# A four-layer graph network on one core: picked tiles go from 2, 2, 2 to 2, 3, 4 in layers 1 to 3, with the node rows split behind the node network

## The chip, the cores and the metric

The kernel runs on one core of a Trainium2 chip. The metric is device microseconds (us) of one execution. Three runs took 8842.29 us in the median (8841.51 to 8842.94). Engines: TensorE (PE, its weight loads PEld), VectorE (DVE), ScalarE (ACT), GpSimd (POOL), and SyncE (SP), which here only issues DMAs. 16 DMA engines move data.

## What is computed

A graph network over N = 5000 nodes and E = 165,000 edges sorted by destination, with rows of D = 64 numbers. After an encoder, each of L = 4 layers does this with its node rows h (in layers 1 to 3 the result is added to x):

```python
m = relu(h[src] + ea) + EPS            # a gather per edge, and an edge feature
logits = m * t
e = exp(logits - segment_max(logits, dst)[dst])
agg = segment_sum(m * e / segment_sum(e, dst)[dst], dst)
h = relu(layernorm((agg + h) @ W1 + b1)) @ W2 + b2
x = x + h;  h = relu(layernorm(x))     # rows of the next layer
```

Then a second graph layer: messages feat[dst] * edge_weight, summed by src. Nothing of that last stage changes.

## The kernel before, in words

**Windows.** A layer's edges are worked in 52 full windows of 2 x 1536 edges (two halves of the edge list, 64 partitions each; W = 1536, K = 12 tiles of 128 edges per half) and 4 half windows. A window's logits stand with the channels on the partitions, so VectorE can scan along the edges: `window` (L1138) does two max scans (L1143, L1144), the difference (L1149), waits for ScalarE's exponential, and does two sum scans (L1155, L1159), with small copies of carries between (L1148, L1151, L1162, L1163) and a copy of the window's index list after the next (L1136, the semaphore idx_ok).

**Gathers.** GpSimd fetches h[src]: 24 indirect DMAs per window (L813), each 128 rows of 64 float32, 32 KB, into one of two buffers xg. PE adds them onto the edge features in PSUM (L888), ScalarE makes logits of them (L1016, L1020).

**Picked tiles.** In layers 1 to 3 HOT = 2 of the 24 gathers per window are replaced. A tile `hot[n]` of 0 and 1 in fp8 (128 partitions by 40 x 128; 125 partitions are used) tells which of the 5000 nodes each of 128 edges has as its source; PE multiplies it with the node rows `hb`, kept as three bf16 parts (`select`, L902, 40 matmuls per tile), ScalarE copies the result to `hx` (L1051), and PE adds it in (L880). The tiles do not depend on the layer: VectorE makes them in layer 0 (`make_hot`, L1174, from a row of indices loaded into `hot_src`), SP stores them to `hot_tab` in DRAM (`keep_hot`, L720), and in layers 1 to 3 loads each back for each window into its only buffer (`load_hot`, L715), once the last pick from it has ended (hot_ps). `select` waits for each tile on a semaphore of its own.

**SP's order.** All of these DMAs are issued by SP, in program order, on one queue. Per window of the loop (`layer`, from L741): features of the window after the next (L648, in layer 0 the edge attributes), its penalties `rp` (L637, written as [2 halves, 64 rows, 1537] with rows repeated, after max_ok and l_ok), its tiles (L715), the store of `sums` (L692, after back_sb), the clear of `run_head` (L697), and in layer 0 the tile stores with the index rows for later windows.

```python
sp.dma_start(rp[b][:, :], pen_v[:, bass.ds(w * W, W + 1)].unsqueeze(1).broadcast_to([2, D, W + 1]))
sp.dma_start(hot_words[n][0:PN, :], hot_tab[n][w])          # PN = 125
```

**PE's order** per window: `forward` of window w + 1 (adds rows), `back` of window w (turns the sums, L918; ScalarE empties them, L1035), `select` of window w + 2.

**The node network** stands between two layers: GpSimd gathers the sums of 40 groups of nodes (L838), and ten chunks go through PE, ScalarE and VectorE in a pipeline written out step by step. SP stores each chunk's new rows to `h_tab` (L700); the next layer's gathers wait for all (tab_out). For the picks of the next layer each step also splits the rows into `hb`: ScalarE writes the first part (L1116), VectorE the rest (L1310 to L1312).

Of the kernel before, what the change touches and what calls it, by code (L numbers as in the profile page):

```python
# [23 lines left out]
F32 = mybir.dt.float32  # L24
# [43 lines left out]
HOT = [0, 2, 2, 2]  # L68
MADE_IN = [0, 0]
# [18 lines left out]
def gnn(nc, x, src, dst, edge_attr, edge_weight, encW, encb, eencW, eencb, W1, b1, lnG, lnB, W2, b2,  # L88
# [18 lines left out]
    with ExitStack() as whole:  # L107
        def sb(name, shape, dt=F32, ctx=whole):
            return ctx.enter_context(nc.sbuf_tensor(name, shape, dt))[tuple([slice(None)] * len(shape))]

        def sem(name):
            return whole.enter_context(nc.semaphore(name))
# [372 lines left out]
        with ExitStack() as c:  # L485
            xg.append(sb("xg1", [P, K, 2, D], F32, c))
            ea = [sb(f"ea{i}", [P, 2, K, D], F32, c) for i in range(2)]
            at = [sb(f"at{i}", [P, NG, GC], F32, c) for i in range(2)]
# [9 lines left out]
            den = [sb(f"den{i}", [P, W], F32, c) for i in range(2)]  # L498
            num = [sb(f"num{i}", [P, W], F32, c) for i in range(2)]
# [35 lines left out]
            hot_cols = sb("hot_cols", [ROWS, max(1, *ROUNDS), P], F32, c)  # L535
# [7 lines left out]
            hot = [sb(f"hot{n}", [P, NT, P], F8, c) for n in range(NHOT)]  # L543
            hot_words = [x.rearrange("p t e -> p (t e)").bitcast(I32) for x in hot]
            hot_srcB = [[sb(f"hot_src{n}_{i}", [P, P], F32, c) for i in range(2)] for n in range(NHOT)]
            hx = [sb(f"hx{i}", [P, max(1, *ROUNDS), 3, 2, D], BF16, c) for i in range(2)]
            h_rest = sb("h_rest", [P, MT, D], F32, c)
# [26 lines left out]
            hot_out, hot_in = ([sem(f"{name}{n}") for n in range(NHOT)] for name in ("hot_out", "hot_in"))  # L574
# [5 lines left out]
            FULL_PAIRS = FULLW // 2  # L580
            def xg_window(l, gr):
                return 16 * (2 * GT - (HOT[l] if gr == NG - 1 else 0))
# [13 lines left out]
            def hot_uses(l, n, w):  # L596
                return FULLW * sum(HOT[m] > n for m in range(l)) + w
# [20 lines left out]
            with nc.Block() as block:  # L618
                @block.sync
                def _(sp):  # L620
# [88 lines left out]
                    def load_hot(l, w):  # L709
                        for n in range(HOT[l]):  # L710
                            if isinstance(w, int) and w == 0:
                                sp.wait_ge(hot_out[n], 16 * FULLW + 16)
                            if not (isinstance(w, int) and w == 0):
                                sp.wait_ge(hot_ps, ps_count(l, w - 1, n))
                            sp.dma_start(hot_words[n][0:PN, :], hot_tab[n][w]).then_inc(hot_in[n], 16)  # L715

                    def keep_hot(l, w, b, more):
                        for j, n in enumerate(made(l)):
                            sp.wait_ge(hot_made, made_count(l, w, j))
                            sp.dma_start(hot_tab[n][w], hot_words[n][0:PN, :]).then_inc(hot_out[n], 16)  # L720
                            if more:
                                load_columns(n, w + 2, b)

                    sp.sem_inc(tab_out, 16)
                    for n in range(NHOT):
                        sp.sem_inc(hot_out[n], 16)
# [118 lines left out]
                def _(pe):  # L845
# [48 lines left out]
                    def select(g, w, l, b):  # L894
                        for n in range(HOT[l]):
                            pe.wait_ge(hot_in[n], 16 * hot_uses(l, n, w) + 16)
                            if n % 2 == 0 and not isinstance(w, int):
                                pe.wait_ge(back_sb, BU * (g - 2) + BU - 1 + n // 2 + BS0)
                            pe.sem_inc(load_go, 1)
                            picked = ps[6 + (b + n // 2) % 2][:, 0:6 * D].rearrange("e (s h d) -> e s h d", s=3, h=2)  # L900
                            for t_ in range(NT):
                                ins = pe.matmul(picked[:, :, n % 2, :], hot[n][0:PN, t_, :], hb[0:PN, t_, :, :],  # L902
                                                start=t_ == 0, stop=t_ == NT - 1, skip_group_check=True)
                            ins.then_inc(hot_ps, 1)
# [17 lines left out]
                    def layer(l):  # L922
                        g0 = l * LW
                        if HOT[l]:
                            pe.wait_ge(hb_ok, MC * l)
# [57 lines left out]
                def _(a):  # L983
# [69 lines left out]
                    def layer(l):  # L1053
# [31 lines left out]
                        for k in range(MC + 3):  # L1085
# [27 lines left out]
                            if k > 2:  # L1113
                                cs = slice((k - 3) * MT, (k - 2) * MT)
                                a.wait_ge(ha_ok, base + k - 2 + 1)
                                a.activation(hb[:, cs, 0, :], h_cur[:, cs, :], ACT.Relu)  # L1116
                                a.activation(h_cur[:, cs, :], h_cur[:, cs, :], ACT.Relu).then_inc(h_ok, 1)

# [4 lines left out]
                def _(v):  # L1123
# [9 lines left out]
                    STEPS = 6  # L1133
# [4 lines left out]
                    def window(g, w, i, l, b, width=W):  # L1138
                        link = Chain(v, dve_step, g * STEPS)
                        v.wait_ge(l_ok, g + 1 + L0)  # L1140
                        if width == W:
                            next_lists(w + 2, b)
                        link(v.tensor_tensor_scan(rx[:, 0:width], rp[b][:, 0:width], zl[:, 0:width], carry[:, 0:1], ALU.min, ALU.max))  # L1143
                        v.tensor_tensor_scan(segmax[:, 0:width][:, ::-1], rp[b][:, 1:width + 1][:, ::-1], rx[:, 0:width][:, ::-1], -BIG,  # L1144
                                             ALU.min, ALU.max).then_inc(max_ok, 1)
                        v.wait_ge(max_ok, g + 1 + M0)
                        v.tensor_scalar(step[:, :], segmax[:, 0:1], carry[:, 0:1], 0.0, ALU.subtract, ALU.max)
                        v.tensor_copy(wmax[:, w:w + 1] if isinstance(w, int) else wmax[:, bass.ds(w, 1)], segmax[:, 0:1])  # L1148
                        v.tensor_tensor(rx[:, 0:width], segmax[:, 0:width], zl[:, 0:width], ALU.subtract).then_inc(diff_ok, 1)  # L1149
                        v.wait_ge(diff_ok, g + 1 + D0)  # L1150
                        link(v.tensor_copy(carry[:, 0:1], segmax[:, width - 1:width]))  # L1151
                        v.wait_ge(ex_ok, g + 1)
                        link(v.tensor_scalar(start2[:, :], carry[:, 1:3], step[:, :], None, ALU.mult))  # L1153
                        v.wait_ge(back_ps, BU * (g - 1) + BP0)
                        v.tensor_tensor_scan(den[b][:, 0:width], keep[b][:, 0:width], rx[:, 0:width], start2[:, 0:1],  # L1155
                                             ALU.mult, ALU.add).then_inc(den_ok, 1)
                        link(v.scalar_tensor_tensor(out=rx[:, 0:width], in0=u[b][:, 0:width], scalar=EPS, in1=rx[:, 0:width],
                                                    op0=ALU.add, op1=ALU.mult))
                        v.tensor_tensor_scan(num[b][:, 0:width], keep[b][:, 0:width], rx[:, 0:width], start2[:, 1:2],  # L1159
                                             ALU.mult, ALU.add).then_inc(sums_ok, 1)  # L1160
                        v.wait_ge(sums_ok, g + 1 + S0)
                        link(v.tensor_copy(carry[:, 1:2], den[b][:, width - 1:width]))  # L1162
                        link(v.tensor_copy(carry[:, 2:3], num[b][:, width - 1:width]))  # L1163

                    def make_hot(g, w, i, l, b):
                        link = Chain(v, list_step, LIST_STEPS + MADE_BEFORE[l] + w)
                        if made(l):
                            v.wait_ge(out_lists, 16 * 6)
                            link(v.tensor_copy(rx[:, 0:NT], code[:, :]))  # L1169
                        for n in made(l):  # L1170
                            v.wait_ge(hot_src_in[b], src_count(l, i))
                            v.wait_ge(hot_out[n], 16 * w + 16)
                            v.sem_inc(gather_go, 1)
# [56 lines left out]
                    SPLIT = [l + 1 < L and HOT[l + 1] > 0 for l in range(L)]  # L1230
                    PER_LAYER = [9 + MC * (6 if SPLIT[l] else 4) for l in range(L)]
# [7 lines left out]
                    for l in range(L):  # L1239
# [45 lines left out]
                        for k in range(MC + 4 if SPLIT[l] else MC + 3):  # L1285
# [21 lines left out]
                            if k > 3 and SPLIT[l]:  # L1307
                                cs = slice((k - 4) * MT, (k - 3) * MT)
                                v.wait_ge(h_ok, base + k - 3)
                                link(v.tensor_tensor(h_rest[:, :, :], h_cur[:, cs, :], hb[:, cs, 0, :], ALU.subtract))  # L1310
                                link(v.tensor_copy(hb[:, cs, 1, :], h_rest[:, :, :]))
                                v.tensor_tensor(hb[:, cs, 2, :], h_rest[:, :, :], hb[:, cs, 1, :], ALU.subtract).then_inc(hb_ok, 1)  # L1312
                            if 2 < k < MC + 3:
# [3 lines left out]
                                for j in range(MT):  # L1317
# [6 lines left out]
                                                ncur[:, 1:2, :].broadcast_to([P, MT, D]), ALU.add).then_inc(ha_ok, 1)  # L1324
                        assert link.n == PER_LAYER[l], link.n
# [478 lines left out]
```

## Time and profile before

| | |
|---|---|
| median of three runs | 8842.29 us |
| the profiled execution | 8840.06 us |
| its span, first to last instruction | 8838.3 us |
| busy: PE, DVE, ACT, POOL | 5279.9, 6573.7, 3371.6, 6519.2 us |
| layer 0, layers 1 to 3, last stage (from the timeline, about) | 0.12 to 1.99 ms, 1.99 to 6.82 ms, 6.82 to 8.84 ms |

The profile is of one execution. A group of instructions reads: line, engine, operation, out<-in, count, busy time, mean ns of one, and the idle time of that engine just before them with what ended it. "SPq" is a DMA issue by SP: its length is the issue and not the transfer. The timeline merges instructions of a line that follow each other; in brackets is the idle time before them.

### The profile page before, as it was taken

The page shows a single profiled execution, that of the slowest core. Times are in us where ns is not written, and L with a number is a line of the kernel's source. Part 1 is how long each engine was busy: PE and PEld are TensorE (multiplying, and loading weights), DVE is VectorE, ACT ScalarE, POOL GpSimd, SP SyncE. Part 2 cuts the span into 40 slices and gives each one's busy share as a digit, 9 for nine tenths or more (in the row PEclk, how much of TensorE's full clock was granted, in tenths as well). Part 3 has the DMA queues.
Part 4 walks back from the last instruction along what each step waited for, and adds up shares of the span by engine and source line. Part 5 has one row for each costly group of instructions (what it writes and reads, how often), then busy time and mean ns, then how long its engine had stood idle before and what let it go on. Part 6 is the DMA issues. An engine that isn't in the chain of part 4 may idle for free. (4 is left out here: it accounts for less than half of the span.)

```text
span 8838.3 us, 108305 instructions
## 1 busy us (share of the span) xinstructions
PE 5279.9 (60%) x31762; PEld 3942.8 (45%) x31762; DVE 6573.7 (74%) x8324; ACT 3371.6 (38%) x4956; POOL 6519.2 (74%) x6157
## 2 busy tenths in 40 slices
PE   2544445455555554555555555555555788888886
PEld 1333333344444443444444444444444444444443
DVE  5999999975666666666666656666666888999886
ACT  1444444444444444444444444444445111111110
POOL 5777777747777776677777757777775788888887
PEclk6666666676766666766666666766666899999998
DMA  5555555535555555355555535555553555556554
GB/s 164 186 186 183 188 188 188 187 121 157 179 179 179 179 179 151 115 178 179 179 179 179 174 100 179 179 179 179 179 179 117 99 101 99 94 101 99 94 101 77
DMA packets 839892, 1354.59 MB, mean 153 GB/s; under 512 B 499870, under 2 KB 555900, under 8 KB 838154
## 3 DMA queue, kind: packets, MB, share of 16 engines
q1 hardware_dynamic: 523256, 1135.94, 36.8%
q0 software_dynamic: 312640, 214.30, 18.2%
q10 hardware_dynamic: 3916, 3.40, 0.2%
q8 instruction: 36, 0.59, 0.0%
q14 instruction: 44, 0.36, 0.0%
HBM read 806.66 MB, written 546.46 MB: 153 GB/s over the span
## 5 line engine op out<-in xcount | busy, mean ns | idle before, releaser
L813 POOL DMA_INDIRECT xg<-h_tab,idx x4656 | 4461.6, 958 | 1638.1 <-issue 1408.3
L1482 POOL DMA_INDIRECT acc<-vm,tgt x1026 | 1603.6, 1563 | 335.4 <-issue 293.1
L888 PE MATMUL zl<-ident,xg 128*128 128x128 f32 x2436 | 509.8, 349 | 1689.6 <-DMA xg<-h_tab,idx 1518.9
L1016 ACT ACTIVATE u<-zl,attrB 128x512 f32<-128x512 f32 (+1 forms) x672 | 723.5, 1116 | 1419.3 <-PE zl L888 1419.1
L902 PE MATMUL turn<-hb,hot 125*128 125x192 bf16 x12480 | 1142.1, 255 | 84.1 <-DMA hot<-hot_tab 78.5
L902 PEld LDWEIGHTS turn<-hb,hot 125*128 125x128 fp8e4 x12480 | 1087.4, 102 | 150.3 <-issue 140.8
L888 PEld LDWEIGHTS zl<-ident,xg 128*128 128x128 f32 x2436 | 333.8, 173 | 1839.2 <-DMA xg<-h_tab,idx 1590.9
L1136 DVE COPY idx<-idx_full 128x24 int32 x208 | 41.6, 200 | 1342.2 <-ACT zl L1020 1321.6
L918 PE MATMUL turn<-ident,den 128*128 128x128 f32 x2592 | 622.3, 404 | 554.1 <-ACT st_all L1035 531.9
L1035 ACT ACTIVATE st_all<-turn 128x512 f32<-128x512 f32 (+1 forms) x1344 | 752.4, 577 | 364.7 <-PE turn L918 362.5
L1555 PE MATMUL zl<-spreadz,lo_hot 128*128 128x512 f32 x1620 | 765.6, 609 | 93.1 <-DVE spreadz L1731 93.1
L1731 DVE TENSOR_TENSOR spreadz<-turn,hi_hot 128x2560 f32<-128x2560 f32 x270 | 762.5, 2824 | 50.9 <-PE rx L1555 9.4
L918 PEld LDWEIGHTS turn<-ident,den 128*128 128x128 f32 x2592 | 496.0, 225 | 633.6 <-ACT st_all L1035 610.3
L1143 DVE TENSOR_TENSOR_SCAN rx<-rp,carry,zl 128x1536 f32<-128x1536 bf16 (+1 forms) x224 | 740.3, 3305 | 34.2 <-ACT zl L1020 33.4
L1155 DVE TENSOR_TENSOR_SCAN den<-keep,start,rx 128x1536 f32<-128x1536 bf16 (+1 forms) x224 | 738.8, 3298 | 28.6 <-DVE start L1153 4.1
L1159 DVE TENSOR_TENSOR_SCAN num<-keep,start,rx 128x1536 f32<-128x1536 bf16 (+1 forms) x224 | 738.8, 3298 | 7.8
L1144 DVE TENSOR_TENSOR_SCAN segmax<-rp,rx 128x1536 f32<-128x1536 bf16 (+1 forms) x224 | 725.5, 3239 | 7.6
L862 PE MATMUL turn<-ident,ea 128*64 128x128 f32 x2592 | 295.3, 414 | 673.2 <-ACT at L1007 607.7
L918 PE MATMUL turn<-ident,num 128*128 128x128 f32 x2592 | 619.7, 420 | 6.8 <-DVE num L1159 5.8
L1174 DVE TENSOR_TENSOR hot<-rx,hot_src 128x5120 fp8e4<-128x5120 f32 x104 | 566.2, 5486 | 16.4 <-DVE rx L1169 16.4
L862 PEld LDWEIGHTS turn<-ident,ea 128*64 128x64 f32 x2592 | 252.1, 219 | 716.0 <-ACT at L1007 628.8
L1042 ACT ACTIVATE step<-step 128x1 f32<-128x1 f32 x224 | 45.4, 203 | 1312.5 <-DVE rx L1149 1312.5
(275 smaller groups left out, 8476.1 us busy)
## 6 DMA issues: line engine op xcount, KB each, us to landing
sums<-st_all SPq DMA_DIRECT2D x208, 1536.0 KB
hot<-hot_tab SPq DMA_DIRECT2D x312, 625.0 KB
ea<-feat SPq DMA_DIRECT2D x158, 768.0 KB
srcB<-src_flat SPq DMA_DIRECT2D x108, 768.0 KB
rp<-run_pen SPq DMA_DIRECT2D x210, 384.2 KB
xg<-h_tab,idx POOLq DMA_INDIRECT x4656
hot_tab<-hot SPq DMA_DIRECT2D x104, 625.0 KB
run_head<-zeros SPq DMA_DIRECT2D x216, 192.0 KB
```

The lines of the kernel that those rows point to most:

```text
L813: g_.indirect_dma_start(xg[b][:, k, h, :], None, h_tab[:, :], bass.IndirectOffsetOnAxis(ap=idx[b][:, h, k:k + 1] if small is None else idx ...
L888: ins = pe.matmul(ps[gr][rows, (k - gr * gt) * P:(k - gr * gt + 1) * P], xg[b][:, k, halves[0]:halves[-1] + 1, :].rearrange("p h d -> p (h ...
L902: ins = pe.matmul(picked[:, :, n % 2, :], hot[n][0:PN, t_, :], hb[0:PN, t_, :, :], start=t_ == 0, stop=t_ == NT - 1, skip_group_check=True)
L918: ins = pe.transpose(ps[6 + (b + r) % 2][:, j * P:(j + 1) * P], sum_v[:, gr * gt + j, :], ident[:, :])
L1035: a.activation(st[b].rearrange("p h k c -> p k h c")[:, gr * gt:(gr + 1) * gt, :, s_ * D:(s_ + 1) * D], ps[6 + (b + r) % 2][:, 0:gt * P].r ...
L1143: link(v.tensor_tensor_scan(rx[:, 0:width], rp[b][:, 0:width], zl[:, 0:width], carry[:, 0:1], ALU.min, ALU.max))
L1144: v.tensor_tensor_scan(segmax[:, 0:width][:, ::-1], rp[b][:, 1:width + 1][:, ::-1], rx[:, 0:width][:, ::-1], -BIG, ALU.min, ALU.max).then_ ...
L1155: v.tensor_tensor_scan(den[b][:, 0:width], keep[b][:, 0:width], rx[:, 0:width], start2[:, 0:1], ALU.mult, ALU.add).then_inc(den_ok, 1)
L1159: v.tensor_tensor_scan(num[b][:, 0:width], keep[b][:, 0:width], rx[:, 0:width], start2[:, 1:2], ALU.mult, ALU.add).then_inc(sums_ok, 1)
L1482: g_.indirect_dma_start(acc[i][:, :], bass.IndirectOffsetOnAxis(ap=tgt[b][:, t_:t_ + 1], axis=0), vm[b][:, t_, :], None, compute_op=ALU.ad ...
L1555: ins = pe.matmul(bank[:, :], lo_hot[b][:, n, :], z[:, part * 512:(part + 1) * 512], start=False, stop=True, skip_group_check=True)
L1731: v.tensor_tensor(spreadz[(XT * b + n) % 2][:, :, :], rows_bank[2][:, at_:at_ + D].unsqueeze(1).broadcast_to([P, NT, D]), hi_hot[b][:, n, ...
```

## The change

- HOT becomes [0, 2, 3, 4]: layer 2 picks three tiles per window and gathers 21, layer 3 picks four and gathers 20. MADE_IN becomes [0, 0, 1, 2]: the third tile is made and stored in layer 1, the fourth in layer 2. Their buffers lie where layer 0 had its turned features `at`, so VectorE waits once per window for feat_out.
- `hot_in` and `hot_out` become one semaphore each: the first pick of a window waits for all of its tiles, and the making of a tile for all earlier stores.
- The split into `hb` leaves the steps of the node network and follows it, in two pieces, through free PSUM banks.
- VectorE: in layer 0 the copy of the index list stands behind the difference, as does the wmax copy in every layer; the two copies of the sums' carries become one.

```diff
-HOT = [0, 2, 2, 2]
-MADE_IN = [0, 0]
+HOT = [0, 2, 3, 4]
+MADE_IN = [0, 0, 1, 2]
...
-            at = [sb(f"at{i}", [P, NG, GC], F32, c) for i in range(2)]
+            with ExitStack() as first_layer:
+                at = [sb(f"at{i}", [P, NG, GC], F32, first_layer) for i in range(2)]
+            hot_later = [sb(f"hot{n}", [P, NT, P], F8, c) for n in range(2, 4)]
...
-            den = [sb(f"den{i}", [P, W], F32, c) for i in range(2)]
-            num = [sb(f"num{i}", [P, W], F32, c) for i in range(2)]
+            sums2 = [sb(f"sums2_{i}", [P, 2, W], F32, c) for i in range(2)]
+            den, num = ([x[:, n, :] for x in sums2] for n in range(2))
...
+            def out_count(l, w):
+                return 16 + 16 * (FULLW * sum(len(made(m)) for m in range(l)) + len(made(l)) * w)
+
+            def in_count(l, w):
+                return 16 * (FULLW * sum(HOT[0:l]) + HOT[l] * (w + 1))
...
                     def load_hot(l, w):
                         for n in range(HOT[l]):
-                            if isinstance(w, int) and w == 0:
-                                sp.wait_ge(hot_out[n], 16 * FULLW + 16)
+                            if isinstance(w, int) and w == 0 and n == 0:
+                                sp.wait_ge(hot_out, out_count(l, 0))
                             if not (isinstance(w, int) and w == 0):
                                 sp.wait_ge(hot_ps, ps_count(l, w - 1, n))
-                            sp.dma_start(hot_words[n][0:PN, :], hot_tab[n][w]).then_inc(hot_in[n], 16)
+                            sp.dma_start(hot_words[n][0:PN, :], hot_tab[n][w]).then_inc(hot_in, 16)
...
                         for n in range(HOT[l]):
-                            pe.wait_ge(hot_in[n], 16 * hot_uses(l, n, w) + 16)
+                            if n == 0:
+                                pe.wait_ge(hot_in, in_count(l, w))
+                                pe.sem_inc(load_go, 1)
                             if n % 2 == 0 and not isinstance(w, int):
                                 pe.wait_ge(back_sb, BU * (g - 2) + BU - 1 + n // 2 + BS0)
-                            pe.sem_inc(load_go, 1)
+                                pe.sem_inc(load_go, 1)
...
-                                a.activation(hb[:, cs, 0, :], h_cur[:, cs, :], ACT.Relu)
                                 a.activation(h_cur[:, cs, :], h_cur[:, cs, :], ACT.Relu).then_inc(h_ok, 1)
+                        if SPLIT[l]:
+                            a.wait_ge(h_ok, base + MC)
+                            for bank, ts_ in SPLIT_ROOMS:
+                                a.activation(bank, h_cur[:, ts_, :], ACT.Copy)
+                                a.activation(hb[:, ts_, 0, :], h_cur[:, ts_, :], ACT.Copy).then_inc(split_ok, 1)
...
                         v.wait_ge(l_ok, g + 1 + L0)
-                        if width == W:
+                        if width == W and l:
                             next_lists(w + 2, b)
...
+                        v.tensor_tensor(rx[:, 0:width], segmax[:, 0:width], zl[:, 0:width], ALU.subtract).then_inc(diff_ok, 1)
+                        if width == W and not l:
+                            next_lists(w + 2, b)
                         v.tensor_copy(wmax[:, w:w + 1] if isinstance(w, int) else wmax[:, bass.ds(w, 1)], segmax[:, 0:1])
-                        v.tensor_tensor(rx[:, 0:width], segmax[:, 0:width], zl[:, 0:width], ALU.subtract).then_inc(diff_ok, 1)
...
-                        link(v.tensor_copy(carry[:, 1:2], den[b][:, width - 1:width]))
-                        link(v.tensor_copy(carry[:, 2:3], num[b][:, width - 1:width]))
+                        link(v.tensor_copy(carry[:, 1:3], sums2[b][:, :, width - 1]))
...
                             v.wait_ge(out_lists, 16 * 6)
+                            if l:
+                                for half in range(2):
+                                    v.wait_ge(feat_out[half], 16 * PAIRS + FT0)
+                                    v.sem_inc(gather_go, 1)
                             link(v.tensor_copy(rx[:, 0:NT], code[:, :]))
+                            v.wait_ge(hot_src_in[b], src_count(l, i))
+                            v.sem_inc(gather_go, 1)
+                            v.wait_ge(hot_out, out_count(l, w))
+                            v.sem_inc(gather_go, 1)
                         for n in made(l):
-                            v.wait_ge(hot_src_in[b], src_count(l, i))
-                            v.wait_ge(hot_out[n], 16 * w + 16)
-                            v.sem_inc(gather_go, 1)
...
-                            if k > 3 and SPLIT[l]:
-                                cs = slice((k - 4) * MT, (k - 3) * MT)
-                                v.wait_ge(h_ok, base + k - 3)
-                                link(v.tensor_tensor(h_rest[:, :, :], h_cur[:, cs, :], hb[:, cs, 0, :], ALU.subtract))
-                                link(v.tensor_copy(hb[:, cs, 1, :], h_rest[:, :, :]))
-                                v.tensor_tensor(hb[:, cs, 2, :], h_rest[:, :, :], hb[:, cs, 1, :], ALU.subtract).then_inc(hb_ok, 1)
...
+                        for n, (bank, ts_) in enumerate(SPLIT_ROOMS if SPLIT[l] else []):
+                            v.wait_ge(split_ok, 2 * l + n + 1)
+                            link(v.tensor_tensor(bank, bank, hb[:, ts_, 0, :], ALU.subtract))
+                            link(v.tensor_copy(hb[:, ts_, 1, :], bank))
+                            v.tensor_tensor(hb[:, ts_, 2, :], bank, hb[:, ts_, 1, :], ALU.subtract).then_inc(hb_ok, 1)
```

## Rows read from the trace of the kernel before

**Rows 1.** Groups of instructions, 3700 to 4900 us, in layer 2.

```profile
L813 POOL DMA_INDIRECT xg<-h_tab,idx x953 | 910.4, 955 | 290.3 <-issue 289.3 <-PE zl L888 0.9
L902 PE MATMUL turn<-hb,hot 125*128 125x192 bf16 x3514 | 320.3, 255 | 6.4 <-DMA hot<-hot_tab 5.1 <-ACT st_all L1035 0.5
...
L1136 DVE COPY idx<-idx_full 128x24 int32 x43 | 9.2, 215 | 340.8 <-ACT zl L1020 340.8
```

**Rows 2.** The page's DMA issues: engine, count, KB each.

```profile
sums<-st_all SPq DMA_DIRECT2D x208, 1536.0 KB
hot<-hot_tab SPq DMA_DIRECT2D x312, 625.0 KB
ea<-feat SPq DMA_DIRECT2D x158, 768.0 KB
...
rp<-run_pen SPq DMA_DIRECT2D x210, 384.2 KB
...
hot_tab<-hot SPq DMA_DIRECT2D x104, 625.0 KB
run_head<-zeros SPq DMA_DIRECT2D x216, 192.0 KB
...
hot_src<-hot_src SPq DMA_DIRECT2D x104, 64.0 KB
```

**Rows 3.** The page's 40 slices of the span: busy share of the DMA engines.

```profile
DMA  5555555535555555355555535555553555556554
```

**Rows 4.** Stretches: start:end, length, busy per engine, PEclk, DMA share, GB/s.

```profile
1988.00:1991.00 3.00, 0.00 (x0) 0.00 (x0) 2.36 (x3) 0.57 (x1) 2.65 (x1) 0.50 0.31 116
...
2013.00:2020.00 7.00, 2.21 (x16) 1.56 (x15) 0.00 (x0) 1.27 (x2) 5.43 (x6) 0.50 0.16 28
4200.00:4203.00 3.00, 3.00 (x40) 3.00 (x38) 2.52 (x5) 0.56 (x2) 2.37 (x3) 1.00 1.04 403
...
4220.00:4226.00 6.00, 4.81 (x24) 4.11 (x25) 5.17 (x3) 4.02 (x7) 4.62 (x5) 0.50 0.26 76
...
1040.20:1041.80 1.60, 0.91 (x9) 0.81 (x10) 1.60 (x1) 0.60 (x1) 1.29 (x2) 0.50 0.12 23
```

**Rows 5.** SP's timeline: the start of layer 1, and one window of it.

```profile
1985.99 0.76 SPq L715 DMA_DIRECT2D hot<-hot_tab  x2
...
3168.06 0.44 SPq L692 DMA_DIRECT2D sums<-st_all  x1
3168.69 0.37 SPq L697 DMA_DIRECT2D run_head<-zeros  x1
3169.34 0.87 SPq L648 DMA_DIRECT2D ea<-feat  x1
3170.57 0.82 SPq L637 DMA_DIRECT2D rp<-run_pen  x1
3171.69 5.54 SPq L715 DMA_DIRECT2D hot<-hot_tab  x2
```

**Rows 6.** VectorE's timeline, one window of layer 0.

```profile
1000.48 0.15 DVE L1163 COPY carry<-num 128x1 f32<-128x1 f32 x1
...
1001.12 10.89 DVE L1174 TENSOR_TENSOR hot<-rx,hot_src 128x5120 fp8e4<-128x5120 f32 x2 [0.25 <-DVE rx L1169]
1012.57 0.18 DVE L1136 COPY idx<-idx_full 128x24 int32 x1 [0.55 <-DVE hot L1174]
...
1019.62 0.14 DVE L1148 COPY wmax<-segmax 128x1 f32 x1
...
1023.04 0.43 DVE L1153 TENSOR_SCALAR start<-carry,step 128x2 f32<-128x2 f32 x1 [1.42 <-ACT rx L1043]
...
1044.29 0.18 DVE L1136 COPY idx<-idx_full 128x24 int32 x1 [0.26 <-DVE hot L1174]
```

**Rows 7.** SP's timeline in the node networks of layer 0 and of layer 3.

```profile
1935.73 50.22 SPq L700 DMA_DIRECT2D h_tab<-h_cur  x10
...
6775.94 39.18 SPq L700 DMA_DIRECT2D h_tab<-h_cur  x10
```

More of the change, by code:

```diff
@@ L487, in gnn @@
             ea = [sb(f"ea{i}", [P, 2, K, D], F32, c) for i in range(2)]
-            at = [sb(f"at{i}", [P, NG, GC], F32, c) for i in range(2)]
+            with ExitStack() as first_layer:
+                at = [sb(f"at{i}", [P, NG, GC], F32, first_layer) for i in range(2)]
+            hot_later = [sb(f"hot{n}", [P, NT, P], F8, c) for n in range(2, 4)]
+            src_later = [[sb(f"hot_src{n}_{i}", [P, P], F32, c) for i in range(2)] for n in range(2, 4)]
             turned = [e.rearrange("p h k d -> p (h k d)").rearrange("p (g c) -> p g c", c=GC) for e in ea]
@@ L534, in gnn @@
             src_t = node_room[0:ROWS, 0:W]
-            hot_cols = sb("hot_cols", [ROWS, max(1, *ROUNDS), P], F32, c)
+            hot_cols = sqjunk.rearrange("p t d -> p (t d)").bitcast(F32).rearrange("p (r e) -> p r e", e=P)[0:ROWS, 0:max(ROUNDS), :]
             with ExitStack() as lists_room:
@@ L542, in gnn @@
             hb = sb("hb", [P, NT, 3, D], BF16, c)
-            hot = [sb(f"hot{n}", [P, NT, P], F8, c) for n in range(NHOT)]
+            hot = [sb(f"hot{n}", [P, NT, P], F8, c) for n in range(2)] + hot_later
             hot_words = [x.rearrange("p t e -> p (t e)").bitcast(I32) for x in hot]
-            hot_srcB = [[sb(f"hot_src{n}_{i}", [P, P], F32, c) for i in range(2)] for n in range(NHOT)]
+            hot_srcB = [[sb(f"hot_src{n}_{i}", [P, P], F32, c) for i in range(2)] for n in range(2)] + src_later
             hx = [sb(f"hx{i}", [P, max(1, *ROUNDS), 3, 2, D], BF16, c) for i in range(2)]
-            h_rest = sb("h_rest", [P, MT, D], F32, c)
             off_t = x_acc.rearrange("p t d -> p (t d)")[0:ROWS, 0:W]
@@ L573, in gnn @@
             hot_src_in = [sem(f"hot_src_in{i}") for i in range(2)]
-            hot_out, hot_in = ([sem(f"{name}{n}") for n in range(NHOT)] for name in ("hot_out", "hot_in"))
+            hot_out, hot_in, split_ok = sem("hot_out"), sem("hot_in"), sem("split_ok")
             LAST_LISTS = sum(E - h * HALF - FULLW * W - s * W // 2 > 0 for s in range(LAST) for h in range(2))
@@ L580, in gnn @@
             FULL_PAIRS = FULLW // 2
+            SPLIT = [l + 1 < L and HOT[l + 1] > 0 for l in range(L)]
+            SPLIT_ROOMS = [(rx.rearrange("p (t d) -> p t d", d=D), slice(0, W // D)),
+                           (turn.rearrange("p (t d) -> p t d", d=D), slice(W // D, NT))]
             def xg_window(l, gr):
@@ L594, in made @@
                 return [n for n in range(NHOT) if MADE_IN[n] == l]
-            def hot_uses(l, n, w):
-                return FULLW * sum(HOT[m] > n for m in range(l)) + w
+            def out_count(l, w):
+                return 16 + 16 * (FULLW * sum(len(made(m)) for m in range(l)) + len(made(l)) * w)
+            def in_count(l, w):
+                return 16 * (FULLW * sum(HOT[0:l]) + HOT[l] * (w + 1))
             def made_count(l, w, j):
@@ L719, in keep_hot @@
                             sp.wait_ge(hot_made, made_count(l, w, j))
-                            sp.dma_start(hot_tab[n][w], hot_words[n][0:PN, :]).then_inc(hot_out[n], 16)
+                            sp.dma_start(hot_tab[n][w], hot_words[n][0:PN, :]).then_inc(hot_out, 16)
                             if more:
@@ L724, in _ @@
                     sp.sem_inc(tab_out, 16)
-                    for n in range(NHOT):
-                        sp.sem_inc(hot_out[n], 16)
+                    sp.sem_inc(hot_out, 16)
                     load(0, 0, 0, True)
@@ L924, in layer @@
                         if HOT[l]:
-                            pe.wait_ge(hb_ok, MC * l)
+                            pe.wait_ge(hb_ok, 2 * l)
                         select(g0, 0, l, 0)
@@ L1132, in _ @@
                     v.sem_inc(diff_ok, D0)
-                    STEPS = 6
+                    STEPS = 5
                     def next_lists(w, b):
@@ L1229, in _ @@
                     assert link.n == LIST_STEPS, link.n
-                    SPLIT = [l + 1 < L and HOT[l + 1] > 0 for l in range(L)]
-                    PER_LAYER = [9 + MC * (6 if SPLIT[l] else 4) for l in range(L)]
+                    PER_LAYER = [9 + MC * 4 + (4 if SPLIT[l] else 0) for l in range(L)]
                     v.wait_ge(pads_ok, 5)
@@ L1284, in _ @@
                         v.wait_ge(out_lists, 16 * 6)
-                        for k in range(MC + 4 if SPLIT[l] else MC + 3):
+                        for k in range(MC + 3):
                             if k < MC:
@@ L1306, in _ @@
                                                 yinv.unsqueeze(2).broadcast_to([P, MT, D2]), ALU.mult).then_inc(y_ok, 1)
-                            if k > 3 and SPLIT[l]:
-                                cs = slice((k - 4) * MT, (k - 3) * MT)
-                                v.wait_ge(h_ok, base + k - 3)
-                                link(v.tensor_tensor(h_rest[:, :, :], h_cur[:, cs, :], hb[:, cs, 0, :], ALU.subtract))
-                                link(v.tensor_copy(hb[:, cs, 1, :], h_rest[:, :, :]))
-                                v.tensor_tensor(hb[:, cs, 2, :], h_rest[:, :, :], hb[:, cs, 1, :], ALU.subtract).then_inc(hb_ok, 1)
-                            if 2 < k < MC + 3:
+                            if k > 2:
                                 cs = slice((k - 3) * MT, (k - 2) * MT)
```

## The prediction

> **What bounds the kernel now.** I read the groups of one stretch of layer 2 first. GpSimd's gathers stand back to back there: busy and idle time together are 1.26 us per gather, and nearly all the idle time is issue, so a window of 22 gathers takes 27.7 us [rows 1]. VectorE waits 340.8 us in 43 windows, 7.9 us each, for ScalarE's logits [rows 1]. By these rows fewer gathers shorten a window, and a tile more to make fits VectorE's slack.
>
> Then I read what the transfers do, since a picked tile trades a 32 KB gather for a 625 KB load [rows 2]. The page's slices show the 16 DMA engines half busy [rows 3], but a slice is 221 us long. Short stretches tell more [rows 4]. In the burst that opens a window all 16 are busy and 403 GB/s move, 25.2 GB/s per engine. At the start of layer 1, with two tile loads just issued [rows 5] and hardly a gather yet, 0.31 of the engines are busy, which is 5 of 16, at 116 GB/s: a tile load runs on five engines, and two loads issued together do not spread further. Gathers alone take 0.16 and 28 GB/s. In the last 6 us before a window's next burst 0.26 and 76 GB/s remain: 48 GB/s over the gathers, what two engines carry. So two engines work on when the other fourteen are done, up to the next burst. In layer 0, by contrast, the rate falls to 23 GB/s, gathers alone, before the burst: there that queue runs empty.
>
> Which two follows from the work. SP issues, per window, the store of sums, the clear, the features, the penalties and two tiles [rows 5]. The penalties are written as a leading 2 (halves) by 64 rows. If they run on two engines, and those are among the tiles' five, each of these two has per window, at 25.2 GB/s: store, clear and features (2,496 KB over 16) 6.3 us; penalties (384.2 KB over 2) 7.8 us; two tiles (625 KB over 5 each) 2 x 5.1 us; 22 gathers (32 KB over 16) 1.8 us [rows 2]. Sum 26.1 us of 27.7. The last stretch says that the gap is smaller still: I take **27.4 us**, nearer the end that was measured. PE's waits for the tiles, 5.1 us in the stretch [rows 1], agree that tiles now land just in time.
>
> The Trainium skill (DMA: Bandwidth & Descriptors, "Why a DMA increments its semaphore by 16 and not by 1") says that a DMA from such a queue goes over the largest number of engines up to 16 that divides the slowest dimension of both its sides, the lowest-numbered ones: 5 for 125 partitions, 2 for a leading 2. The 0.31 agrees for the tiles; that the penalties share two of the five is borne out by the 48 GB/s alone. If they lay apart, the sum would be that of the second rival.
>
> **The change part by part.** The window's length becomes the largest of GpSimd's, VectorE's and these two engines' work.
>
> *Layer 1* gathers as before (27.7 us), but makes and stores tile 2 and loads its columns: one more 625 KB on the five engines, 5.1 us, and 64 KB over 16, 0.2 us. 27.4 + 5.3 = 32.7 us, +5.0. VectorE's own work would be layer 0's window, 31.7 us, less one tile of two that take 10.9 us: 26.3 us [rows 6], so it hides.
>
> *Layer 2* drops one gather (GpSimd 26.5 us), loads three tiles and stores tile 3: 27.4 + 2 x 5.1 + 0.2 - 0.1 = 37.7 us, +10.0.
>
> *Layer 3* drops two gathers (GpSimd 25.2 us) and loads four tiles: 27.4 + 10.2 - 0.2 = 37.4 us, +9.7. PE picks two tiles more, 2 x 3.65 us (320.3 us for 3,514 matmuls, 40 per tile [rows 1]); in a window of 37 us they hide.
>
> Is the queue always fed? A pick now waits for all tiles of its window at once, and each tile's next load waits for its pick. While picks run (4 x 3.65 = 14.6 us), the two engines have the store, clear, features and penalties of 14.1 us ahead of the first tile, so they do not run dry. New waits on SP (hot_made before the tile's store) stand behind the store of sums; VectorE's tile is done by then. VectorE's new wait for the tile's earlier store holds up only the next tile, in a window that has 6 us to spare. The waits on feat_out are long met, and cost VectorE two semaphore updates.
>
> 50 windows of 52 a layer load their tiles inside the loop: 50 x (5.0 + 10.0 + 9.7) = **+1235 us**.
>
> *VectorE copies.* In layer 0 VectorE sets the pace: a window is 31.7 us against 24 gathers at 1.26, 30.2 [rows 6]. The list copy (0.18) and the wmax copy (0.14) move into the wait of 1.42 us for ScalarE, and one carry copy (0.15) goes. At most 0.47 us a window; as starts overlap by up to half, I take 0.3: 52 x 0.3 = **-16 us** (0 to -24). The lists come some 9 us later to GpSimd, which needs them a window ahead: free, as its 30.2 us fit. In the other layers copies do not matter.
>
> *Node rows split behind the node network.* In layer 0 ten stores of node rows take 50.2 us, in layer 3, which splits nothing, 39.2 us [rows 7]. The tail before the gathers shortens by 11 us in each of layers 0 to 2: **-33 us**. The split itself (four ScalarE and six VectorE instructions over 2,560 elements) is not in this trace in that form. It runs beside the first window's 22 gathers, so it costs 0 if those cover it and at most the 11 us if it holds up the first window; I take 0, because 22 x 1.26 us is more than twice that.
>
> *Layer starts.* The first pick of layer 3 waits for four tiles in place of one, 15 us later, partly under the gathers: 0 to +10, taken **+8 us**. One semaphore in place of several and the shared room cost nothing: they add no instruction to a window.
>
> Sum: 8840.1 (the profiled execution, 2.2 us under the median) + 1235 - 16 - 33 + 8 = **10,034 us**, say 10,035.
>
> Bounds: with 26.1 us as the two engines' work now the excess is 3.7 + 8.6 + 8.4 = 20.7 us in 50 windows, 1035 us; less 57 for the gains, 9818. With 27.7 us and a tile at the 116 GB/s of the row (5.5 us) it is 5.7 + 11.1 + 10.8 = 27.6 us in 52 windows, 1435 us: with 10 for starts and no gains 10,285.
>
> **The rivals.** *The transfers have room* (faster, 0.12). The page's DMA row at half busy speaks for it, and GpSimd's lack of waits [rows 1, 3]. Then the layers follow GpSimd: 52 x 1.26 = 66 us in layer 2 and 131 in layer 3, with 16 and 33 from the copies and the node network: 8840 - 246 = 8594. It decides at the point where the two engines' work with four tiles is below 25.2 us, which needs 27 us today to be under 15. The 76 GB/s before each burst speak against it. The Trainium skill, on the same page ("Where 436 GB/s comes from"), gives 435 GB/s as the ceiling of all sixteen together; by that rule alone the 6 MB of a layer 3 window take 14 us, and this rival would hold. The burst's 403 agrees with the ceiling; the 76 shows that it is not what ends a window.
>
> *Penalties and tiles lie on different engines* (0.03). The tiles' five then have 18.3 us today: layer 1 stays under 27.7; layer 2 comes to 28.6 (+0.9) and layer 3 to 28.3 (+0.6): +75 - 41, about 8875, around no change. But then nothing would run on two engines up to the next burst.
>
> *The loop of picks and loads opens* (0.04): if the store, features and penalties are not queued when the tiles land, the two engines wait for a pick, 3.65 us, in each of 150 windows: +550, 10,580.
>
> **How the numbers follow.** My case has 0.81. It alone gives 9818 to 10,285; I reach a little lower, to 9700, for windows in which a part of the added load still finds gaps. A measurement of this kernel can tell about 0.2%, 18 us, from no change. Faster 0.12 (the first rival); within 0.2% 0.02 (part of the second); slower 0.86.
>
> **What would show it.** Right: in layers 1, 2 and 3 windows of 32 to 33, 37 to 38 and 37 us; PE's picks waiting for the tiles in nearly every window; GpSimd waiting for PE's groups, which it hardly does now; 76 GB/s for more than half of a window; no wait of VectorE worth naming on tile stores. Layer 0 shorter by 16 us and the tail before each layer's first gather by 11. Wrong: gathers still back to back at 1.26 us in layer 3, or a rate that falls to that of gathers alone before a burst there.

## The result and the profile after

The changed kernel takes **9916.3 us** (median of 8 runs, 9899.2 to 9929.1) against 8841.9 us (8 runs, 8836.2 to 8846.4): a ratio of 1.1216, 95% interval 1.1204 to 1.1229. The profiled execution took 9914.3 us with a span of 9912.5, against 8840.1 and 8838.3 before: 1074.2 us of span to account for.

Where they lie is read from one instruction that stands once in each window, VectorE's first scan. These rows give its first and last start in layers 0, 1, 2 and 3; the kernel before:

```profile
L1143 DVE TENSOR_TENSOR_SCAN rx<-rp,carry,zl x56: 1820/3415/3417, 186.3 to 1882.7; 128x1536 f32<-128x1536 bf16 x52, 128x768 f32<-128x768 bf16 x4
L1143 DVE TENSOR_TENSOR_SCAN rx<-rp,carry,zl x56: 1821/3416/3453, 2023.0 to 3496.9; 128x1536 f32<-128x1536 bf16 x52, 128x768 f32<-128x768 bf16 x4
L1143 DVE TENSOR_TENSOR_SCAN rx<-rp,carry,zl x56: 1820/3416/3521, 3635.8 to 5109.7; 128x1536 f32<-128x1536 bf16 x52, 128x768 f32<-128x768 bf16 x4
L1143 DVE TENSOR_TENSOR_SCAN rx<-rp,carry,zl x56: 1820/3416/3458, 5249.0 to 6722.9; 128x1536 f32<-128x1536 bf16 x52, 128x768 f32<-128x768 bf16 x4
```

and the changed kernel:

```profile
L1157 DVE TENSOR_TENSOR_SCAN rx<-rp,carry,zl x56: 1820/3422/3423, 186.4 to 1865.8; 128x1536 f32<-128x1536 bf16 x52, 128x768 f32<-128x768 bf16 x4
L1157 DVE TENSOR_TENSOR_SCAN rx<-rp,carry,zl x56: 1821/3415/3418, 1995.1 to 3677.5; 128x1536 f32<-128x1536 bf16 x52, 128x768 f32<-128x768 bf16 x4
L1157 DVE TENSOR_TENSOR_SCAN rx<-rp,carry,zl x56: 1820/3415/3417, 3807.6 to 5708.8; 128x1536 f32<-128x1536 bf16 x52, 128x768 f32<-128x768 bf16 x4
L1157 DVE TENSOR_TENSOR_SCAN rx<-rp,carry,zl x56: 1821/3415/3417, 5845.0 to 7798.1; 128x1536 f32<-128x1536 bf16 x52, 128x768 f32<-128x768 bf16 x4
```

Subtract first from last: the layers took 1696.4, 1473.9, 1473.9 and 1473.9 us, and now 1679.4, 1682.4, 1901.2 and 1953.1. That is -17.0, +208.5, +427.3 and +479.2. The gaps between layers shrank from 140.3, 138.9 and 139.3 us to 129.3, 130.1 and 136.2. Before, three layers were equal to 0.1 us, as one engine's pace makes them; now each has a pace of its own. The mean window (from scan to scan, windows 2 to 50) is 31.4, 32.0, 36.5 and 37.5 us, after 31.8, 27.7, 27.7 and 27.7.

The groups that answer to [rows 1], for layer 2 of the changed kernel, 4100 to 5500 us:

```profile
L821 POOL DMA_INDIRECT xg<-h_tab,idx x807 | 770.2, 954 | 625.9 <-DVE idx L1150 391.5 <-issue 234.4
L912 PE MATMUL turn<-hb,hot 125*128 125x192 bf16 x4680 | 472.7, 272 | 527.8 <-DMA hot<-hot_tab 527.8
L1194 DVE TENSOR_TENSOR hot<-rx,hot_src 128x5120 fp8e4<-128x5120 f32 x39 | 214.2, 5491 | 271.0 <-DMA hot_tab<-hot 271.0
```

A gather still costs 0.95 us and 0.3 of issue, but GpSimd now stands 391.5 us for the lists, which VectorE copies only behind ScalarE's logits, and those need PE's picks. PE's own wait at the head of this chain is 527.8 us for the tiles, 13.5 us in each of 39 windows and all of its idle time in that group; it was 5.1 us in 44 windows. VectorE's 271.0 us for the tile stores is new too.

What the DMA engines do in one window of layer 3 (6515 to 6552 us, 40 slices of 0.93 us; busy tenths of the 16 engines, then GB/s, then the two kinds of queue):

```profile
DMA  5999979994222312232554853332333333333434
GB/s 218 414 411 409 374 219 333 420 341 127 80 76 79 85 40 79 79 84 64 123 148 142 159 144 134 135 127 122 138 127 133 127 127 133 133 127 127 151 134 157
...
q1 hardware_dynamic: 1231, 5.62, 39.8%
q0 software_dynamic: 640, 0.66, 9.6%
```

The window has three parts: a burst of 8 us at up to 420 GB/s; some 9 us near 80 GB/s; then 127 GB/s with 3 tenths of the engines up to the next burst. The first part is everybody's, the second that of two engines, the third that of five, and there is no fourth. SP's queue alone (q1: packets, MB, share of the 16 engines), in the second part (6525 to 6530 us) and in the third (6543 to 6551 us), shows the two counts, 1.9 and 5.1 engines:

```profile
q1 hardware_dynamic: 63, 0.22, 11.9%
...
q1 hardware_dynamic: 209, 1.04, 31.9%
```

Over the windows of layer 3 the packets in the trace leave this queue empty for 0.1 us of 37.5, and in layers 1 and 2 for less. SP's timeline of the same stretch says what the engines carry:

```profile
6514.75 0.43 SPq L701 DMA_DIRECT2D sums<-st_all  x1
6515.39 0.37 SPq L706 DMA_DIRECT2D run_head<-zeros  x1
6516.35 0.67 SPq L657 DMA_DIRECT2D ea<-feat  x1
6517.37 0.80 SPq L646 DMA_DIRECT2D rp<-run_pen  x1
6530.67 10.01 SPq L724 DMA_DIRECT2D hot<-hot_tab  x4
...
6552.15 0.44 SPq L701 DMA_DIRECT2D sums<-st_all  x1
```

The four tiles are issued from 6530.67 on, and four, then five engines move them until about 6552. The two engines with penalties are not in step, though. Sorted by size (a tile's row has 5120 bytes, a penalty row 3074), the packets in the trace show one engine with tiles of the window before until 6523, 8 us after the store of sums was issued, and with its penalties only from 6530 on, about when the other engine's end. PE's picks begin when that last engine has delivered:

```profile
6524.49 15.73 PE L912 MATMUL turn<-hb,hot 125*128 125x192 bf16 x158 [10.55 <-DMA hot<-hot_tab]
```

On average over the span the DMA engines are still half busy, in slices of mostly 4 or 5 tenths, nearly as in [rows 3]: the mean hardly moved while the bound did.

The gains that were forecast are there. VectorE's copies of the list and of wmax in layer 0 now stand just ahead of its wait for ScalarE; in [rows 6] they stood apart from it:

```profile
1011.84 0.17 DVE L1150 COPY idx<-idx_full 128x24 int32 x1
1011.92 0.15 DVE L1165 COPY wmax<-segmax 128x1 f32 x1
1011.99 0.14 DVE L1167 COPY carry<-segmax 128x1 f32<-128x1 f32 x1
1013.54 0.38 DVE L1169 TENSOR_SCALAR start<-carry,step 128x2 f32<-128x2 f32 x1 [1.41 <-ACT rx L1053]
```

And the ten stores of node rows in layer 0 take 38.7 us instead of the 50.2 of [rows 7]; the first gather of layer 1 follows (SP's timeline, then GpSimd's):

```profile
1918.24 38.72 SPq L709 DMA_DIRECT2D h_tab<-h_cur  x10
...
1959.31 0.95 POOL L821 DMA_INDIRECT xg<-h_tab,idx  x1 [25.90 <-DMA h_tab<-h_cur]
```

### The profile page after: what moved, and what is told of

The parts are those of the page before. It is cut to its first block and busy times, and to the rows that moved or that the text cites. A ratio compares the mean times of both kernels' runs of the same rounds, so it can differ in the third digit from the quotient of the medians.

```text
span 9912.5 us, 123584 instructions
## 1 busy us (share of the span) xinstructions
PE 5745.5 (58%) x38470; PEld 4503.3 (45%) x38470; DVE 7140.0 (72%) x8237; ACT 3352.3 (34%) x5032; POOL 6365.2 (64%) x6001
## 5 line engine op out<-in xcount | busy, mean ns | idle before, releaser
L821 POOL DMA_INDIRECT xg<-h_tab,idx x4500 | 4310.6, 958 | 2771.1 <-DVE idx L1150 1366.6
L912 PE MATMUL turn<-hb,hot 125*128 125x192 bf16 x18720 | 1890.5, 272 | 1924.8 <-DMA hot<-hot_tab 1924.8
L912 PEld LDWEIGHTS turn<-hb,hot 125*128 125x128 fp8e4 x18720 | 1814.8, 109 | 2023.1 <-issue 1978.1
L928 PE MATMUL turn<-ident,sums 128*128 128x128 f32 x5184 | 1094.0, 384 | 933.1 <-ACT st_all L1045 893.7
L1194 DVE TENSOR_TENSOR hot<-rx,hot_src 128x5120 fp8e4<-128x5120 f32 x208 | 1137.3, 5488 | 638.9 <-DMA hot_tab<-hot 613.6
L928 PEld LDWEIGHTS turn<-ident,sums 128*128 128x128 f32 x5184 | 896.2, 222 | 1076.2 <-ACT st_all L1045 995.7
L1061 ACT ACTIVATE hx<-turn 128x384 bf16<-128x384 f32 (+1 forms) x260 | 119.1, 458 | 2513.0 <-PE turn L912 2512.9
L1171 DVE TENSOR_TENSOR_SCAN sums<-keep,start,rx 128x1536 f32<-128x1536 bf16 (+1 forms) x224 | 738.9, 3299 | 30.0 <-DVE start L1169 0.2
L1175 DVE TENSOR_TENSOR_SCAN sums<-keep,start,rx 128x1536 f32<-128x1536 bf16 (+1 forms) x224 | 738.8, 3298 | 7.8
L1573 PE MATMUL rx<-spreadz,lo_hot 128*128 128x512 f32 x1080 | 507.5, 592 | 0.0
L1573 PEld LDWEIGHTS zl<-spreadz,lo_hot 128*128 128x128 f32 x1620 | 295.5, 196 | 406.7 <-issue 269.4
```

The source lines that it names most:

```text
L821: g_.indirect_dma_start(xg[b][:, k, h, :], None, h_tab[:, :], bass.IndirectOffsetOnAxis(ap=idx[b][:, h, k:k + 1] if small is None else idx ...
L928: ins = pe.transpose(ps[6 + (b + r) % 2][:, j * P:(j + 1) * P], sum_v[:, gr * gt + j, :], ident[:, :])
L1194: v.tensor_tensor(hot[n][:, :, :], rx[:, 0:NT].unsqueeze(2).broadcast_to([P, NT, P]), hot_srcB[n][b].unsqueeze(1).broadcast_to([P, NT, P]) ...
L1573: ins = pe.matmul(bank[:, :], lo_hot[b][:, n, :], z[:, part * 512:(part + 1) * 512], start=False, stop=True, skip_group_check=True)
```

## Experiments

The theory: a tile load (125 partitions) runs on five DMA engines and the penalties (a leading 2) on two of those five, and the work of these two engines is the window. Its rivals: five engines are too few whatever the penalties do; the wait for all tiles at once holds PE; the rest of the change costs something.

**Tiles on all engines.** The tiles' DRAM table gets 128 rows, and the tile is stored and loaded whole (the three rows more are not used):

```
-    hot_tab = [dram(f"hot_tab{n}", [FULLW, PN, NT * P // 4], I32) ...
+    hot_tab = [dram(f"hot_tab{n}", [FULLW, P, NT * P // 4], I32) ...
-    sp.dma_start(hot_words[n][0:PN, :], hot_tab[n][w]).then_inc(hot_in, 16)
+    sp.dma_start(hot_words[n][:, :], hot_tab[n][w]).then_inc(hot_in, 16)
...
-    sp.dma_start(hot_tab[n][w], hot_words[n][0:PN, :]).then_inc(hot_out, 16)
+    sp.dma_start(hot_tab[n][w], hot_words[n][:, :]).then_inc(hot_out, 16)
```

> The changed kernel with the tiles' table 128 rows wide instead of 125, so that loads and stores of tiles move 640 KB each (15 KB more) but can be cut over all 16 DMA engines. Theory (two DMA engines hold the penalties and a fifth of every tile, and their work is the window): that work falls to 20.9, 22.4 and 22.3 us in layers 1 to 3 (6.3 + 7.8 + 1.8, and 1.6 per tile), below GpSimd's 27.7, 26.5 and 25.2 us, so windows of 27.7, 26.5 and 25.2 to 26.5 us and a time of 8580 to 8680 us, faster than the kernel before. Rival 1 (the bytes of the tiles as such, or the waits on them): nothing falls, 9880 to 9960 us. Rival 2 (the single wait for all tiles of a window): about 9900 us less what the quicker landing gives, above 9500 us.

Measured: 8740.0 us (8734.8 to 8740.8), ratio to the kernel before 0.9881 (0.9866 to 0.9896). Three rows more a tile, 2.4% more bytes, take 1176 us away. The Trainium skill (DMA: Bandwidth & Descriptors, "Why a DMA increments its semaphore by 16 and not by 1") has 16 engines for a 128-partition tile; that the tiles' cost goes agrees.

It is 60 us over what was expected. Windows of layers 1 and 2 are GpSimd's (27.7 and 26.7 us), but those of layer 3 take 27.9 instead of 25.2, by turns some 25 and some 31 us. Its groups, 5300 to 6300 us, in layer 3:

```profile
L821 POOL DMA_INDIRECT xg<-h_tab,idx x721 | 688.2, 955 | 312.5 <-issue 212.8 <-DVE idx L1150 99.7
L912 PE MATMUL turn<-hb,hot 125*128 125x192 bf16 x5720 | 523.6, 258 | 90.5 <-DMA hot<-hot_tab 89.0 <-ACT st_all L1045 1.4
```

Tiles still land late in part of the windows. SP's timeline there (penalties, then the four tiles, of two windows in a row):

```profile
5631.83 0.79 SPq L646 DMA_DIRECT2D rp<-run_pen  x1
5632.92 9.83 SPq L724 DMA_DIRECT2D hot<-hot_tab  x4
...
5656.15 0.59 SPq L646 DMA_DIRECT2D rp<-run_pen  x1
5664.40 10.08 SPq L724 DMA_DIRECT2D hot<-hot_tab  x4
```

In one window the tiles are issued right behind the penalties, in the next 8 us later. A candidate: the penalties, still on two engines, stand ahead of the tiles there. The run with both edits, below, bears on it.

**Penalties on all engines.** Each half gets its own DMA, to 64 partitions; the tiles stay on five:

```
-    sp.dma_start(rp[b][:, :], pen_v[:, bass.ds(w * W, W + 1)].unsqueeze(1)
-                 .broadcast_to([2, D, W + 1])).then_inc(rp_in[b], 16)
+    for h in range(2):
+        sp.dma_start(rp[b][h * D:(h + 1) * D, :], run_pen[bass.ds(h * HALF + w * W, W + 1)]
+                     .partition_broadcast(D)).then_inc(rp_in[b], 16)
```

> The changed kernel with the penalties loaded by two DMAs of 64 rows each, in place of one with a leading 2; tiles as they are, on five engines. Theory: the two engines lose 7.8 us and get 1.0 us back, so windows of 27.7 (GpSimd), 29.7 and 30.7 us in layers 1 to 3 where the changed kernel has 32.0, 36.5 and 37.5; time 8980 to 9120 us. Rival 1 (the tiles alone, on their five engines, are the limit and the penalties run elsewhere): 9880 to 9960 us. Rival 2 (the single wait): 9880 to 9960 us.

Measured: 9086.5 us (one run), inside what was expected; windows 27.7, 30.6 and 30.7 us in layers 1 to 3. Taking 7.8 us of penalties off two of the five engines takes 5.9 us off layer 2's window and 6.8 off layer 3's. So the penalties are on engines that carry tiles, and these two are the last ones. Five engines with four tiles and no penalties are still too few: 30.7 us against GpSimd's 25.2.

**Only two tiles picked.** Everything of the change but the tiles: HOT and MADE_IN as before.

```
-HOT = [0, 2, 3, 4]
-MADE_IN = [0, 0, 1, 2]
+HOT = [0, 2, 2, 2]
+MADE_IN = [0, 0]
```

> The changed kernel with 2, 2, 2 picked tiles, all made in layer 0, as before: everything else of the change stays (split behind the node network, fewer copies, one semaphore for all tiles of a window). Theory: windows of 27.7 us in layers 1 to 3, 31.4 in layer 0, and the node networks' tails 11 us shorter: 8785 to 8810 us, 0.4 to 0.6% faster than before. Rival (the single wait for all tiles costs by itself, because the second tile lands 5 us after the first and the first pick now waits for it): windows of layers 1 to 3 longer by up to 5 us, 8850 to 9500 us.

Measured: 8792.7 us (8791.8 to 8795.5) beside 8845.5 for the kernel before on the same chip, ratio 0.9943 (0.9929 to 0.9956). Copies, node rows and shared rooms are worth 53 us together, and windows of layers 1 to 3 are at 27.7 us, although the first pick waits for both tiles here too. The whole loss is the tiles'.

**Each pick waits for its own tile.** One semaphore for each tile's loads in place of one for all (four finished ones are used again, from the counts IN0 that they end on):

```
-            hot_out, hot_in, split_ok = sem("hot_out"), sem("hot_in"), sem("split_ok")
+            hot_out, split_ok = sem("hot_out"), sem("split_ok")
+            hot_in, IN0 = (in_dst, out_dst, out_pen, out_h), (48, 32, 32, 16 * NC_CHUNK)
-    if n == 0:
-        pe.wait_ge(hot_in, in_count(l, w))
-        pe.sem_inc(load_go, 1)
+    pe.wait_ge(hot_in[n], IN0[n] + 16 * (FULLW * sum(HOT[m] > n for m in range(l)) + w + 1))
+    pe.sem_inc(load_go, 1)
```

> The changed kernel with a semaphore per tile for the loads, so that each pick waits for its own tile alone, as before the change. Theory (the two engines' work is the window, whatever waits for it): 9890 to 9940 us, no change. Rival (the single wait delays the first pick, and with it every later load): at least 150 us less, below 9770 us.

Measured: 9958.9 us (one run), no gain at all, and 19 us above what was expected. The wait for all tiles at once costs nothing that this run shows, so that rival falls: windows are 32.3, 37.5 and 37.3 us, and SP's queue is still empty for only 0.1 us of each. What PE waits for is the work in that queue, and an earlier start of a pick leaves that work as it is.

**Both transfers on all engines.** The first two edits together:

> The changed kernel with both: tiles 128 rows wide and penalties by two DMAs of 64 rows. With the tiles alone on 16 engines layer 3 still has windows of 27.9 us, alternately short and long, and picks that wait for tiles. Theory (the two engines with the penalties are again just late there: store, clear, features, penalties and four tiles behind each other are 6.3 + 7.8 + 6.4 + 1.8 = 22.3 us from the store of sums on, with the landing close to GpSimd's 25.2): with the penalties spread that is 15.5 us, and layer 3 comes to GpSimd's 25.2 us or a little above, at most 26.5 (PE's and ScalarE's loop with four picks); layers 1 and 2 stay at 27.7 and 26.5. Time 8600 to 8680 us. Rival (the loop from a pick over the next load to the next pick, or PE's loop, is what layer 3 waits for): layer 3 stays at 27.5 us or more, 8720 to 8750 us.

Measured: **8602.6 us** (8597.0 to 8604.1, 5 runs), ratio 0.9730 (0.9716 to 0.9743): faster than both kernels, and inside what was expected. Layer 3's groups, 5300 to 6300 us:

```profile
L822 POOL DMA_INDIRECT xg<-h_tab,idx x794 | 758.9, 956 | 241.9 <-issue 230.7 <-PE zl L897 11.3
L913 PE MATMUL turn<-hb,hot 125*128 125x192 bf16 x6362 | 547.7, 250 | 1.1 <-ACT st_all L1046 0.8
```

Gathers stand back to back again, with little but issue between them (11.3 us are waits for PE), and no pick waits for a tile. One window of it, 5620 to 5645 us, in 40 slices of 0.63 us:

```profile
DMA  2010201123998989799998999989999899999802
GB/s 49 3 39 13 43 10 33 20 39 112 374 433 354 462 324 367 196 183 284 433 442 331 290 192 239 218 261 390 402 380 405 339 393 413 369 405 369 292 13 53
```

Beside the row of the changed kernel above, this is the whole case: the same four tiles, and 6 us of hardly any transfers stand ahead of each burst. Windows are 27.8, 26.5 and 25.2 us in layers 1 to 3, GpSimd's 22, 21 and 20 gathers by 1.26 us. Layer 3's 25.2 in place of 27.9 also bears out the candidate of the first run: there, the penalties were still in the tiles' way.

**The kernel before, with either edit.** If the two engines stood just under GpSimd's window there, freeing them changes nothing in the time, and the rate before a burst falls to that of gathers.

> The kernel before, with its tiles 128 rows wide, on 16 engines. Theory (before the change GpSimd's gathers set the window, the two engines were only just below): no change, 8825 to 8855 us; but the two engines' queue runs empty before each burst, so the last 6 us before a burst fall from 76 GB/s to the gathers' 28. Rival (the two engines already set the pace before): windows shorter than 27.7 us, over 20 us faster.

> The kernel before, with its penalties by two DMAs of 64 rows. Theory: no change, 8825 to 8855 us, and the stretch at 76 GB/s (two engines beside the gathers) is gone, since it was the penalties that put two of the tiles' five engines behind. Rival (the penalties run on other engines than the tiles): the stretch at 76 GB/s is gone too, but the tiles land as late after the burst as before.

Measured: 8842.5 us with 128-row tiles (ratio 1.0003, 0.9993 to 1.0012) and 8844.0 us with two penalty transfers (one run). Both are the time of before. The stretch ahead of a burst in layer 2, which had 0.26 and 76 GB/s in [rows 4], with the tiles spread:

```profile
4250.00:4255.00 5.00, 4.30 (x20) 3.63 (x21) 4.66 (x3) 3.38 (x7) 3.82 (x4) 0.50 0.15 27
```

and with the penalties spread:

```profile
4250.00:4254.50 4.50, 3.97 (x21) 3.45 (x22) 4.47 (x3) 3.10 (x6) 3.45 (x4) 0.60 0.15 29
```

Either edit empties the stretch. With either, the last packet of a window's tiles ends 21 us after the burst begins, by the packets in the traces; before it was 29 us. So the rival on record with the penalties' run, tiles that land as late as before, falls too. The two engines that worked on in the stretch carried both transfers, and before the change they hid under GpSimd with next to no margin: SP's queue was empty for 0.1 to 0.2 us of a window, and with either edit it is for 6.4 to 6.5.

## Why the prediction was right, and where its sizes were off

**The bound.** Right: the two shared DMA engines became the window in layers 1 to 3. PE's waits for tiles, 527.8 us in layer 2's stretch, are the sign that was named, and the two spreading edits, alone and together, show the cause. The first rival (transfers have room) fails in the changed kernel, but its price was sound: it gave 8594 us for layers that follow GpSimd, and the run with both transfers spread is that kernel, at 8602.6. The second rival (different engines) falls by the two runs on the kernel before and the one with the penalties spread. The third (the loop of picks and loads opens) was priced at 10,580 us; nothing near it came, and separate waits change the windows little. Whether the long windows in layer 3 of the first run are such a loop is not shown.

**The tiles' term** was mis-sized: +1235 was forecast, and the layers give 208.5 + 427.3 + 479.2 = +1115. By layer, +250, +500 and +485 were forecast. Layer 3, which only loads tiles, has the window that was forecast, 37.5 us against 37.4. Layers 1 and 2, which also store a tile, have 32.0 and 36.5 against 32.7 and 37.7, and this is some 95 of the 120 us. So the step that failed is the price of a window with a tile store in it, 5.3 us for the store and its columns; from the same 27.4 us, the windows give 4.6 in layer 1 and 4.1 in layer 2. The value of 27.4 us for before, taken by the stretch at 76 GB/s instead of the sum, 26.1, fits layer 3, and the queue that is empty for only 0.1 to 0.2 us of a window before bears it out; from 26.1, layer 3 would have come to 36.1.

Why a window with a store is shorter stays open. Added up from the durations of the queue's packets in the trace of after, each of the two engines has 21 us of tiles (four of 25 rows, 0.21 us a row), 8.3 of penalties (64 rows, 0.13 us each), 6.1 of store and features and some 1 of clear and small ones in layer 3: 36.4 us. Layer 2 comes to 36.5, layer 1 to 31.7, and the kernel before to 26.2. The gathers' packets, 20 to 22 on each engine, come on top. Against the windows this leaves 1.1 us for them in layer 3, nothing in layer 2, 0.3 in layer 1 and 1.5 before, so in layer 2 they overlap with the others; no run tells why there and not elsewhere. With separate waits layer 2 has 37.5 us, so the store alone does not explain it. A smaller part of the 120 us, some 25, is that the first windows of a layer were taken as full: layer 2 starts with two windows of 27 us before the long ones come.

**The gains.** Copies: -16 forecast, -17.0 in layer 0. Node network: -33 and +8 for starts forecast, -25 together; the three gaps give -11.0, -8.8 and -3.1, which is -23. The last one holds the later start of layer 3, 8 us of 11, as forecast: its first scan comes 43 us after its first gather, where layer 1 has 36. The split beside the first window cost nothing that shows. The run with two picked tiles puts these gains at 53 us in one piece, against 49 forecast for copies and stores.

**The signs.** Windows of 32.0, 36.5 and 37.5 stand beside 32 to 33, 37 to 38 and 37. Three signs were wrong. GpSimd was to wait for PE's groups; it waits for VectorE's list copies (391.5 us in the stretch), which is the same delay one step further on, since the copy waits for logits made from the picks. VectorE was to have no wait worth naming on tile stores; it has 271.0 us in 39 windows of layer 2, 6.9 each. These stores run on the tiles' five engines, so behind the same two. The prediction had this wait hold up only the next tile, in a window with 6 us to spare; it is longer than that. In layer 2 VectorE still waits for logits behind it (142.2 us in 38 windows), so it does not end a window there; in layer 1 only 23.1 us of that wait are left in 2200 to 3500 us, so VectorE is close behind the two engines. And 76 GB/s was to fill more than half of a window: 80 fills a quarter and 127, five engines' rate, half.

## What to carry to other kernels

Ask of each large transfer how many DMA engines carry it, and add up the work of the fullest engine, not the mean: here the mean stood at half while two engines set the time. Before a fast path gets more transfers, look whether the rate just ahead of the next burst falls to what is known to run there; where it doesn't, some engines have no room. The remedy can be a matter of shape: 128 rows for 125, and two transfers for one with a leading 2, turned a loss of 12% into a gain of 2.7%.

## What was not expected

The changed kernel and the one with a wait for each tile differ by 43 us (9916.3 and one run at 9958.9) in the direction that more freedom would not suggest; and layer 2's window is 1 us shorter than layer 3's with the same work on the two engines (36.5 and 36.4 us by packets, gathers left out), but not so with separate waits (37.5 and 37.3). The order in which loads, stores and gathers meet on the engines may matter by a microsecond; no run tells how, and this is left open. So is the alternation in layer 3 of the first run, of which only the cure is shown. Nor was it expected that the two full engines would run some 8 us apart in layer 3, so that PE's picks wait for one of them alone; what sets that distance is open too.
